# Degree column in the neighbour sums, stepwise weight set-up, last pair's element-wise steps on VectorE, new step order

### What is the reference?

```python
deg = adj.sum(-1)
s1 = jnp.einsum('bnm,bnmd->bnd', adj, h_mod)
mean = s1 / deg_safe
s2 = jnp.einsum('bnm,bnmd->bnd', adj, h_mod * h_mod)
var = jax.nn.relu(s2 / deg_safe - mean * mean)
mx = jnp.max(jnp.where(mask, h_mod, -NEG_BIG), axis=2)
mn = jnp.min(jnp.where(mask, h_mod, NEG_BIG), axis=2)
m = jnp.concatenate([mean, mx, mn, jnp.sqrt(var + EPS)], axis=-1)
m_cat = jnp.concatenate([x, m, m * (log_deg / AVG_D_LOG), m * (AVG_D_LOG / log_deg)], axis=-1)
x = layernorm(x + m_cat @ W_post + b_post)
m = relu(relu(x @ W1 + b1) @ W2 + b2)
msg = relu(adj @ m)
# r, z, n: gates of a GRU from msg and x
x = layernorm(x + (1.0 - z) * n + z * x)
```

### What does the change do?

- The columns for the neighbour sums get a 129th column of ones, so that the degree comes out of the float32 products, in place of separate one-column products in bf16.
- The weight set-up becomes steps of the first pair, in the same order lists as all other work (`W_TURN`, `W_SUM`, `W_GRU`, `JOIN`, `CENTRE_W`, `BIAS`). Most weight loads move from ScalarE's queue to SyncE's; the rows of the GRU's bias are made on GpSimd instead of VectorE. ScalarE issues three loads and runs one small copy ahead of its first real step.
- In the last pair, thirteen kinds of element-wise steps run on VectorE instead of GpSimd.
- All numbers that order the steps are new (one line of TensorE and one of VectorE are shown).

```diff
+    ("SELECT", 0, 0): (-511.39, -544.30, -509.10), ("SELECT", 0, 1): (-509.66, -525.17, -506.78),
...
+    ("CENTRE_W", 0, 0): (-652.62, -516.57, -534.90), ("JOIN", 0, 0): (-597.45, -544.89, -555.94),
...
+WEIGHT_STEPS = ("W_TURN", "W_SUM", "W_GRU", "JOIN", "BIAS", "CENTRE_W")
...
-    pairs = [(n, j) for j in range(NPAIR) for n in steps]
+    pairs = [(n, j) for j in range(NPAIR) for n in steps if j == 0 or n[0] not in WEIGHT_STEPS]
...
+LATE = ("AMP", "ATT", "YPART", "YH", "H", "M2R", "MINUS", "PLUS", "ZPART", "RH", "NARG", "YO", "OUT")
+
+
+def late(n, q):
+
+    return n[0] in LATE and q.j == NPAIR - 1
...
+        blank = sb("blank", [P, 2])
+        w_added = sb("w_added", [D + 1, 3 * D])
...
-        c_sq = [sb(f"c_sq{i}", [P, H, 2 * D]) for i in range(2)]
+        c_sq = [sb(f"c_sq{i}", [P, H, 2 * D + 1]) for i in range(2)]
...
+        def amplified(e, q):
+            e.wait_ge(emptied, through(later(pool_step(q, "U", 0), pool_step(q, "U", 1))))
+            e.wait_ge(log_s, q(1, 1))
+            if some(n := q(1)):
+                e.wait_ge(y_part_s, n)
+            e.tensor_tensor(u_amp[:], u_p[:, :, D:2 * D], columns(log_deg[:]), ALU.mult).then_inc(u_amp_s, 1)
...
+        def h_less_new(e, q):
+            if some(n := q(1)):
+                e.wait_ge(z_part_s, n)
+            e.wait_ge(h_s, q(1, 1))
+            e.wait_ge(n_new_s, q(1, 1))
+            e.tensor_tensor(h_minus_n[:], h[:], n_new[:], ALU.subtract).then_inc(minus_s, 1)
...
             sp.dma_start(wc_pm[0:D, 0:D], w_pre[D:2 * D, :]).then_inc(first_in, 16)
             sp.dma_start(x_t[0][0:D, :], x_tr[0]).then_inc(x_ld[0], 16)
-            sp.dma_start(ident[:], ident_c).then_inc(first_in, 16)
-            sp.dma_start(w_tok[0:D, 0:D], w_pre[D:2 * D, :]).then_inc(first_in, 16)
-            sp.dma_start(w_tok[0:D, D:2 * D], w_pre[0:D, :]).then_inc(first_in, 16)
-            sp.wait_ge(v_pre, 1)
-            sp.dma_start(w_tok[D:D + 1, D:2 * D], row(b_pre)).then_inc(first_in, 16)
             sp.dma_start(adj_f[0][:], adj_tr[0].rearrange("(h p) n -> p h n", p=P)).then_inc(adj_ld[0], 16)
             sp.dma_start(match[:], match_c).then_inc(match_in, 16)
             sp.dma_start(mbias[:], mbias_c).then_inc(match_in, 16)
+            sp.dma_start(ident[:], ident_c).then_inc(ident_in, 16)
             sp.dma_start(x_t[1][0:D, :], x_tr[1]).then_inc(x_ld[1], 16)
-            sp.dma_start(gru_raw[:, 0], w_ih.rearrange("(c p) d -> p c d", c=2)).then_inc(weights_in, 16)
-            sp.dma_start(gru_raw[:, 1], w_hh.rearrange("(c p) d -> p c d", c=2)).then_inc(weights_in, 16)
-            sp.dma_start(b_raw[:, 0, :], row(b_ih)).then_inc(weights_in, 16)
-            sp.dma_start(b_raw[:, 1, :], row(b_hh)).then_inc(weights_in, 16)
             sp.dma_start(adj_f[1][:], adj_tr[1].rearrange("(h p) n -> p h n", p=P)).then_inc(adj_ld[1], 16)
+            scalers = lambda w: w.rearrange("p (s d) -> p s d", s=3)
+            for rows, k in ((w_ext[0:D, :], 2), (w_ext[D:P, :], 3), (w_sum[:], 3), (w_ms[0:D, :], 1),
+                            (w_ms[D:P, :], 4)):
+                sp.dma_start(scalers(rows), post_rows[:, k:k + 9:4, :]).then_inc(weights_in, 16)
+            sp.wait_ge(v_pre, 2)
+            sp.dma_start(w_x[0:D, 0:D], post_rows[:, 0, :]).then_inc(weights_in, 16)
+            sp.dma_start(w_x[D:D + 1, 0:D], row(b_post)).then_inc(weights_in, 16)
+            sp.dma_start(gru_raw[:, 0], w_ih.rearrange("(c p) d -> p c d", c=2)).then_inc(gru_in, 16)
...
                 pe.wait_ge(emptied, through(later(past, pool_step(q, "V", b))))
                 pe.wait_ge(of_pair(adj_ld, q, b), q.j // 2 * 16 + 16)
-                pe.wait_ge(narrowed, q(2, b + 1))
-                adj_fp, adj_b = of_pair(adj_f, q, b), adj_of(q, b)
+
+                adj_fp = of_pair(adj_f, q, b)
                 for nh in range(H):
                     r = slice(nh * P, (nh + 1) * P)
                     for half in range(H):
-                        pe.matmul(pool_ps[:, c + nh * N:c + nh * N + 2 * D], adj_fp[:, half, r],
-                                  c_sq[b][:, half, :], start=(half == 0), stop=(half == H - 1))
-                    for half in range(H):
-                        i = pe.matmul(pool_ps[:, c + nh * N + 2 * D:c + nh * N + 2 * D + 1],
-                                      adj_b[:, half, r], ones_col[:], start=(half == 0), stop=(half == H - 1))
+                        i = pe.matmul(pool_ps[:, c + nh * N:c + nh * N + 2 * D + 1], adj_fp[:, half, r],
+                                      c_sq[b][:, half, :], start=(half == 0), stop=(half == H - 1))
...
+            def turn_weights(c, past):
+                empty(past)
+                pe.wait_ge(ident_in, 16)
+                pe.transpose(pool_ps[0:D, c:c + D + 1], w_tok[:, D:2 * D], ident[0:D + 1, 0:D + 1]).then_inc(filled, 1)
+
+            def turn_gates(c, past):
+                empty(past)
+                pe.wait_ge(ident_in, 16)
+                pe.wait_ge(gru_in, GRU)
                 for i in range(2):
-                    for c in range(2):
-                        at = 4 * BANK + (2 * i + c) * 96
-                        last = pe.transpose(main_ps[0:D, at:at + 96], gru_raw[:, i, c, :], ident[0:96, 0:96])
-                last.then_inc(t_pre, 1)
-
-            def sum_weights():
-
-                pe.wait_ge(a_pre, 1)
+                    for k in range(2):
+                        at = c + (2 * i + k) * 96
+                        last = pe.transpose(pool_ps[0:D, at:at + 96], gru_raw[:, i, k, :], ident[0:96, 0:96])
+                last.then_inc(filled, 1)
+
+            def sum_weights(q, c, past):
+
+                pe.wait_ge(emptied, through(later(past, pool_step(q, "W_TURN"))))
                 pe.wait_ge(v_pre, W_SUMMED)
-                pe.matmul(main_ps[0:D + 1, 5 * BANK:5 * BANK + 3 * D], wa_t[:], w_sum[:], start=True, stop=True
-                          ).then_inc(t_pre, 1)
...
+            def turned_out(k, c):
+                act.wait_ge(filled, through(k))
+                copy(wa_t[:], pool_ps[0:D, c:c + D + 1]).then_inc(emptied, 1)
...
             act.wait_ge(v_pre, 1)
-            for rows, k in ((w_ext[0:D, :], 2), (w_ext[D:P, :], 3), (w_sum[:], 3), (w_ms[0:D, :], 1),
-                            (w_ms[D:P, :], 4)):
-                act.dma_start(scalers(rows), post_rows[:, k:k + 9:4, :]).then_inc(weights_in, 16)
-            act.dma_start(w_x[0:D, 0:D], post_rows[:, 0, :]).then_inc(weights_in, 16)
-            act.dma_start(w_x[D:D + 1, 0:D], row(b_post)).then_inc(weights_in, 16)
-            act.dma_start(w1_s[D:P, :], w1).then_inc(weights_in, 16)
-            act.dma_start(b1_s[:], b1.rearrange("(d a) -> d a", a=1)).then_inc(weights_in, 16)
-            act.dma_start(w2_s[0:D, :], w2).then_inc(weights_in, 16)
-            act.dma_start(w2_s[D:D + 1, :], row(b2)).then_inc(weights_in, 16)
+            act.dma_start(w_tok[D:D + 1, D:2 * D], row(b_pre)).then_inc(first_in, 16)
+            act.dma_start(w_tok[0:D, 0:D], w_pre[D:2 * D, :]).then_inc(first_in, 16)
+            act.dma_start(w_tok[0:D, D:2 * D], w_pre[0:D, :]).then_inc(first_in, 16)
+            copy(blank[:, 1:2], blank[:, 0:1])
             act.wait_ge(v_pre, READY)
             pairs()
...
+            def centre_weights(q):
+
+                dve.wait_ge(emptied, through(pool_step(q, "W_SUM")))
+                dve.wait_ge(v_pre, W_JOINED)
+                dve.tensor_tensor(w_x[:], w_added[:], w_x[:], ALU.add).then_inc(v_pre, 1)
+
...
+                for n, q in in_order(VECTOR_STEPS | GPSIMD_STEPS):
+                    name, b, i = n
+                    if n in GPSIMD_STEPS and not late(n, q):
+                        continue
                     if name == "FOLD":
-                        if first(q, b, i - 1):
-                            centre_weights()
                         fold(q, b, i)
...
+            def bias_rows():
+
+
+                nil = lambda n: zero[0:1, :].to_broadcast([1, n])
+                pool.wait_ge(gru_in, GRU)
+                pool.tensor_tensor(b_gru[:, 0:2 * D], b_raw[:, 0, 0:2 * D], b_raw[:, 1, 0:2 * D], ALU.add).then_inc(bias_s, 1)
+                pool.tensor_tensor(b_gru[:, 2 * D:3 * D], b_raw[:, 0, 2 * D:3 * D], nil(D), ALU.add).then_inc(bias_s, 1)
+                pool.tensor_tensor(b_gru[:, 3 * D:4 * D], b_raw[:, 1, 2 * D:3 * D], nil(D), ALU.add).then_inc(bias_s, 1)
+                pool.wait_ge(bias_s, 3)
...
             def pairs():
-                for (name, b, i), q in in_order(GPSIMD_STEPS):
+                for n, q in in_order(GPSIMD_STEPS):
+                    name, b, i = n
+                    if late(n, q):
+                        continue
                     if name == "STAT":
```

(223 more changed lines are left out.)

201 lines of the change are left out of this document (80 added, 121 removed), and 39 rows, old and new, of tables (GPSIMD_STEPS, POOL_STEPS).

### What does the profiler show before the change?

The page is one execution under the profiler, slowest core; times in us unless marked ns, Lnnn a source line. Parts: engine busy times, 40 slices in busy tenths (PEclk is TensorE's granted clock), DMA queues, the critical chain, the costliest instruction groups (busy, mean ns, idle before and its releaser), DMA issues.

```text
span 686.2 us, 16674 instructions
## 1 busy us (share of the span) xinstructions
PE 630.5 (92%) x5883; PEld 438.1 (64%) x5885; DVE 594.7 (87%) x687; ACT 479.5 (70%) x942; POOL 388.1 (57%) x677
## 2 busy tenths in 40 slices
PE   7878999999999999999999999999999999998781
PEld 4556666666666666766666676676666676665541
DVE  5998888999999899999989999998989999988801
ACT  2665677787877777787777778777777778766411
POOL 2420638464746748464755847474674746464555
PEclk7999999999999999999999999999999999999996
DMA  4100001010000101010010101000010010000001
GB/s 133 32 2 13 28 6 36 5 36 6 21 17 13 36 14 35 12 36 14 4 35 12 36 13 36 12 22 17 12 39 26 5 30 12 1 10 1 9 0 23
DMA packets 22345, 14.61 MB, mean 21 GB/s; under 512 B 11768, under 2 KB 22138, under 8 KB 22266
## 3 DMA queue, kind: packets, MB, share of 16 engines
q1 hardware_dynamic: 20902, 13.26, 7.0%
q10 hardware_dynamic: 1364, 0.30, 0.2%
HBM read 11.46 MB, written 2.10 MB: 20 GB/s over the span
## 4 chain that ended last, share of the span: by engine, by line
PE 55%; DVE 21%; POOL 10%; issue 9%; ACT 2%; ACTq 1%; POOLq 0%; DVEq 0%
PE main_ps L536 20%; DVE ext L897 17%; PE pool_ps L485 5%; PE pool_ps L527 4%; PE pool_ps L611 3%; PE pool_ps L515 3%; PE pool_ps L576 3%; PE pool_ps L578 3%; PE pool_ps L577 3%; PE pool_ps L598 2%; POOL m_r L1146 2%; PE pool_ps L591 2%; POOL stats_h L1126 2%; POOL h L1136 2%; DVE table L909 2%
## 5 line engine op out<-in xcount | busy, mean ns | idle before, releaser
L897 DVE TENSOR_TENSOR ext<-main_ps,ext 128x1024 f32<-128x1024 f32 x384 | 469.1, 1222 | 48.6 <-PE main_ps L536 40.3
L536 PE MATMUL main_ps<-onehot,tab_t 32*128 32x256 f32 x3328 | 243.7, 403 | 20.6 <-DVE ext L897 16.9
L536 PEld LDWEIGHTS main_ps<-onehot,tab_t 32*128 32x128 f32 x3328 | 149.3, 184 | 80.7 <-DVE ext L897 54.8
L744 ACT ACTIVATE onehot<-pool_ps,mbias 128x512 f32<-128x512 f32 (+1 forms) x224 | 146.4, 656 | 47.0 <-PE pool_ps L527 46.4
L527 PE MATMUL pool_ps<-adjt_all,match 128*128 128x256 bf16 x448 | 87.7, 279 | 4.5 <-DMA mbias<-in_mbias 2.7
L909 DVE TENSOR_TENSOR table<-table,c_val 128x104 f32<-128x104 f32 (+3 forms) x128 | 83.6, 653 | 5.7 <-ACT c_val L695 5.4
L695 ACT ACTIVATE tab_t<-pool_ps 128x512 f32<-128x512 f32 (+1 forms) x128 | 66.2, 518 | 31.4 <-PE pool_ps L515 29.1
L515 PE MATMUL pool_ps<-ident,table 128*128 128x128 f32 x416 | 66.5, 286 | 3.8 <-ACT ms_t L695 3.3
L527 PEld LDWEIGHTS pool_ps<-adjt_all,match 128*128 128x128 bf16 x448 | 30.3, 97 | 58.5 <-ACT onehot L744 18.4
L515 PEld LDWEIGHTS pool_ps<-ident,table 128*128 128x128 f32 x416 | 47.0, 144 | 23.2 <-ACT ms_t L695 7.0
L1095 POOL TENSOR_SCALAR log_c<-log_deg 128x4 f32<-128x4 f32 x16 | 4.2, 262 | 101.5 <-ACT log_deg L795 101.4
(11 more groups left out here) (134 smaller groups left out, 1027.7 us busy)
## 6 DMA issues: line engine op xcount, KB each, us to landing
adj_f<-in_adj_tr SPq DMA_DIRECT2D x32, 256.0 KB, 2.8
x_t<-in_x_tr SPq DMA_DIRECT2D x32, 64.0 KB, 2.1
out<-y_out SPq DMA_DIRECT2D x16, 128.0 KB, 2.2
match<-in_match SPq DMA_DIRECT2D x1, 448.0 KB, 4.3
w_ext<-in_w_post ACTq DMA_DIRECT2D x2, 48.0 KB
w_ms<-in_w_post ACTq DMA_DIRECT2D x2, 48.0 KB
ident<-in_ident SPq DMA_DIRECT2D x1, 64.0 KB
w_sum<-in_w_post ACTq DMA_DIRECT2D x1, 48.0 KB
```

What stands on the lines that cost most here:

```text
L536: return pe.matmul(main_ps[:, at:at + N], tab_t[b][rows, i * P:(i + 1) * P], onehot[i // 2][rows, t * N:(t + 1) * N], start=True, stop=True)
L744: act.activation(onehot[d][:, 0:n], pool_ps[:, c:c + n], ACT.Relu, bias=mbias[:]).then_inc(emptied, 1)
L897: dve.tensor_tensor(ext[b][:], main_ps[:, c:c + 2 * BANK], ext[b][:], ALU.max).then_inc(folded, 1)
```

### What were the times without the change?

| | |
|---|---|
| time, median of 3 runs | 687.73 us (687.55 to 687.75) |
| the profiled execution: its own time, and its span | 688.13 us, 686.2 us |
| busy share of the span: TensorE, its weight load, VectorE, ScalarE, GpSimd | 92%, 64%, 87%, 70%, 57% |
| 0 to 30 us: TensorE, VectorE busy; granted clock | 23.57, 20.79 us; 0.83 |
| 130 to 330 us: TensorE, VectorE busy; granted clock | 193.48, 186.15 us; 1.00 |
| 640 to 686.2 us: TensorE, VectorE, GpSimd busy; granted clock | 27.15, 13.23, 23.73 us; 0.84 |

### What happened to the run time?

Faster: a run takes 2.9% less time than it did.

The changed kernel takes 667.68 us (median of 4 runs, 666.17 to 669.12) against 687.64 us for the kernel before; the ratio is 0.9706, with a 95% interval of 0.9686 to 0.9725. The profiled execution took 667.25 us, its span is 665.5 us.

A forecast was written before the change was run, and what follows sets the result against it. In the middle TensorE (193.48 of 200 us busy) and VectorE (186.15) were taken to hold each other, TensorE nearer to full. Start, middle and end gave 687.7 - 4 - 5 - 4 = 674.7 us, with 8 chances in 10 for 667 to 682.

The forecast's parts named there:

- Start, 4 us: Before the first selection: values some 3 us sooner, set-up out of the way, part merely moved between folds; 4 us gained.
- Column in the middle, 5 us: Middle, TensorE's neighbour sums: 0.25 us saved a graph, 8 us in 32, about 60% let through by VectorE's folds: 5 us.
- the way to the other side: New order makes one fold per pair wait 1.2 us more: 16 pairs lose 19 us, time ends near 694 us.
- End, 4 us: Last pair's chain: some 13 element-wise steps, each 0.31 us shorter on VectorE than on GpSimd; 4 us gained.

### Why was the prediction right, and where it fell short?

The prediction was 674.7 us with a range of 667 to 682; the kernel took 667.68, 20 us less than before. It stayed in the range by 0.7 us, and one of its four executions (666.17) lies below it, so that the range held is partly luck. The main cause is threefold: the 12 pairs of graphs in the middle became 9.4 us shorter (39.32 to 38.53 us a pair) because TensorE, which sets their pace, is both busy and idle less (37.92 to 37.45 and 1.40 to 1.09); the first fold came 6.8 us sooner, because ScalarE issues three weight loads instead of eleven ahead of its first values and the weight set-up no longer stands before the first selection; and the stretch after the last fold became 4.5 us shorter.

**Start, 4 us: right in its steps, too small.** The steps were that ScalarE's loads hold up the first values by some 3 us, that the set-up leaves the way to the first selection, and that part of it merely moves between the folds. The first values left 2.9 us sooner (7.03 against 9.96) and the first fold 6.8; at the 72nd fold 5.9 of that were left. With eleven loads put back on ScalarE, behind its three new ones, the changed kernel took 671.83 us, 4.15 more, and the delay of the first fold (5.0 us) was still there at the last (5.1). That run had nearly the granted clock of the kernel before over 10 to 20 us (0.54 against 0.53), yet needed 9.4 us from the first values to the first fold against 12.5: by this estimate the moved work, with the shorter neighbour sums, is worth 3.1 us. The remaining 0.8 goes with the granted clock, 0.83 in the changed kernel, which the sum had not counted.

**Column in the middle, 5 us: near, by luck in its parts.** The step counted 0.25 us of TensorE for each graph and let 60% of it through. With the column alone in the kernel before, 6.0 us were gained (682.38 against 688.37). The parts were off in opposite ways: TensorE's busy time fell by 0.39 us a pair rather than 0.5, and 0.37 of it reached the period rather than 60%. VectorE had 2.86 us of idle time in each pair, which fits that it filtered little. In the new order the column is worth less: without it the changed kernel took 670.0 us, 2.3 more, and 0.23 of the 0.31 us of busy time reached the period.

**Order: the step that failed.** The new order entered only as the way to the other side, 19 us lost, and stood in the sum with nothing. It gained: the changed kernel without the column takes 38.76 us a pair against 39.32, 0.56 us in each, and 6.7 of the 9.4 us of the 12 pairs; counted the other way round, on top of the column, it gained 5.0 (467.4 to 462.4). The sum missed the measured time by 7.0 us. By the profiled spans, which shrank by 20.7 us where the terms add up to 13, the miss is 7.7: 5.3 in the middle, 1.9 in the start and 0.5 in the end.

Part of the order's gain can be named: before, two short table steps of VectorE started just behind GpSimd steps that read SBUF and took 0.91 and 0.67 us instead of 0.37 and 0.26. Moving those two steps one fold later in the kernel before gained 2.9 us (ratio 0.9951, 0.9935 to 0.9968) or 0.20 us a pair, though VectorE's busy time fell by 0.69. A mean of 630 ns for a step half the size of one with 580 ns was there to be seen before. The Trainium skill, page "SBUF — State Buffer", section "Who interferes with whom", states that a VectorE instruction with two SBUF inputs contends with a GpSimd instruction that reads SBUF; the trace agrees, 0.91 us against 0.37. The remaining 0.36 us a pair has not been taken apart by a run. TensorE's idle time before its selections fell from 8.9 us in the 12 pairs to 1.4 in the new order without the column, but its waits for ScalarE before the products that turn the tables rose from 2.8 to 8.0.

**End, 4 us: right, by two causes and a loss.** The step was 13 steps at 0.31 us each, with a little more from less queueing behind the pair before and a little lost to waits. Measured are 4.5 us. With seven of the kinds of steps put back on GpSimd the kernel took 669.7 us, 2.0 more, and the stretch through these seven grew by 3.4 us: 2.0 for their price, the rest because steps of the pair before then queue among them. The price was set a little high: some of the steps, as `h` and `y_out`, take 0.61 us on GpSimd and not 0.73, and `h` took 0.75 on VectorE, beside a GpSimd step of the pair before. Against the gain, the products that only keep TensorE busy before the last pair's transposes now end 1.5 us after `h` is there (644.22 against 642.75), which was not foreseen.

### What carries over to other kernels?

When a change replaces the order of the work, price the order as a term of its own, with both signs: look for short instructions whose mean is above that of larger ones of the same kind, and see what runs beside them. When two engines alternate, split the period into busy and idle time of each; here a saving on the engine that is nearer to full came through for the most part (0.37 of 0.39 us in one order, 0.23 of 0.31 in the other), one on the other engine only as far as it shortened the first one's waits (0.20 of 0.69). Work that stands between the first load and the first step of the chain was worth its length to the end here: first values that left 4.3 us later made the last fold 5.1 us later. Read the granted clock of such a start beside its length.

### What did the runs show of the hardware?

The stretching of a two-input VectorE step behind a GpSimd step was the surprise: 0.37 to 0.91 us beside a GpSimd step of 0.72. It also runs the other way: with the 1.02 us table step running, GpSimd's `r_h` showed 1.30 us in the kernel with the two moved steps, against 0.73 alone. It depends on the start: in the kernel before `r_h` mostly started within 0.03 us of that table step and took 1.60 us, in the changed kernel about half-way through it and took 1.08.

TensorE's granted clock goes with a part of the time at both ends. At the start, the eight products that turn the first table took 1.92 us in the changed kernel, at a granted clock of 0.83 over 10 to 20 us, and 1.09 in the kernel with seven steps back on GpSimd, whose start is the same, at 1.00. At the end, in the changed kernel, and in the one without the column, TensorE was idle 2.07 us before the last post layer, waiting for VectorE. Here is the window of the changed kernel behind that, then those of the kernel without the column. In the first the granted clock was 0.66 over 635 to 640 us, so TensorE ran part of it at the lower of its two levels, 1.2 GHz; 29 of the products that only keep TensorE busy took 7.31 us and the transposes began 1.5 us after `h`. In the second it stayed at 1.00; 30 products took 6.64 us and the transposes began 0.4 us after `h` (647.45 against 647.03). What makes the clock fall in one and not in the other was not tried.

```profile
635.00:640.00 5.00, 4.78 (x18) 2.87 (x18) 1.69 (x5) 0.91 (x2) 0.00 (x0) 0.66 0.00 0
```

```profile
635.00:640.00 5.00, 2.93 (x18) 2.66 (x17) 4.00 (x6) 0.91 (x2) 2.25 (x4) 1.00 0.12 26
640.00:645.00 5.00, 5.00 (x26) 2.77 (x26) 2.27 (x6) 0.91 (x2) 0.24 (x1) 1.00 0.00 0
```
